# Down biases moved from the shared pairs to the last sums, and eight buffers for rows and for last sums

## The chip, the cores and the metric

The kernel runs on one core of one Trainium2 chip. The time is the device time of one execution in microseconds (us); lower is better. The core has a matrix engine (PE, with its weight loads shown apart as PEld), a vector engine (DVE), a scalar engine (ACT), a general engine (POOL, GpSimd), a queue engine that mostly issues transfers (SP), and 16 DMA engines that all queues share. Every engine works through its own instructions in order and waits on semaphores.

## The reference, cut to what matters

The whole model embeds images and text, adds an attention block, and ends with a mixture of experts. The change touches only the last step, for each token vector `xt` (32 x 153 tokens of 192 numbers):

```python
w_full = ...                      # [T, 16]: weights of the 4 picked experts, 0 for the others
up = silu(einsum('td,edh->teh', xt, Wu) + bu)
gt = einsum('td,edh->teh', xt, Wg) + bg
act = up * gt * w_full[:, :, None]
y = einsum('teh,ehd->td', act, Wd) + w_full @ bd
sh = silu(xt @ sWu + sbu) * (xt @ sWg + sbg)
y = y + sh @ sWd + sbd            # shared expert
out = h + y
```

The terms `w_full @ bd` and `sbd` are the down biases: one product of a token's 17 weights (16 experts, and a 1 for the shared expert) with a 17 x 192 table.

## The kernel before, in words

Tokens lie in 40 tiles of 128 rows (8 turns of 4 images, 5 tiles each; the fifth tile of a turn has 4 x 25 image rows that count). Three phases follow each other, with little overlap:

1. Embedding, attention and routing, turn by turn, in an order written out by hand (`ORDER`). Routing leaves the weights of each token in `wkeep` (17 columns, the last is 1.0), and POOL scatters each token's normalized row with its weights to four places of the DRAM table `xs`, sorted by expert (L769, 20 scatters for each turn). The normalized rows also go to DRAM unsorted (`xd`, L612).
2. 104 pairs of 128-row blocks (`SEQUENCE`): pairs 0 to 19 are "shared" (all tokens through the shared expert, rows from `xd`), pairs 20 to 103 are "expert" pairs (rows from `xs`). All pairs run the same software pipeline, whose loop stands in `block.tensor`: in step q PE transposes the rows of pair q+1 (`turn_rows`, L1358), multiplies pair q up (`up_gate`, L1586 to L1592), transposes the activations of pair q-1 (`turn_act`) and multiplies pair q-2 down (`down`, L1614 to L1617). ACT and DVE split the values in a high and a low float32r part between these steps. SP loads the rows of pair q into `xr[q % SLOTS_X]` (`load_pair`); it waits first until pair q - SLOTS_X is weighed (L656, L657). For an expert pair it also reads four numbers of a table into registers (L671), and issues two transfers (L674). With the shared pairs 6 to 9 SP also issues 16 copies that fill the ends of the experts' rows in `xs` (`init_rows`, L617 and L620). The result of a shared pair is added to `h2` in SBUF by DVE (L1313). The result of an expert pair is weighed by ACT (block 0, L953) and DVE (block 1, L1325) into `ysb`, and POOL scatters it to `ytok` in DRAM, four rows for each token (L789).
3. The last sums: once every row of `ytok` has landed, SP loads the four rows of every token of tile k into `yt[k % SLOTS_T]` (L687, or four pieces for a fifth tile, L691), DVE adds them up and adds `h2` (`add_up`, L1334 to L1336), and ACT issues the store to the output (L959, L962). SP loads tile k only when sum k - SLOTS_T is done (L683), and DVE writes `ot[k % SLOTS_T]` only when the store before has landed (L1332). PE and POOL have nothing to do here.

Before, the down biases are part of every shared pair: PE transposes the `wkeep` tiles of its two blocks (two transposes behind L1603), ACT copies them out of PSUM (`wt`, L939), and PE begins each of the two down products with a product of `wt` and the bias table `bdn` (L1614), in full float32 where its neighbours are float32r.

Of the kernel before, what the change touches and what calls it, by code (L numbers as in the profile page):

```python
# [15 lines left out]
ALU = mybir.AluOpType  # L16
# [4 lines left out]
P = 128  # L21
NB = 32
BB = 4
TURNS = NB // BB
# [5 lines left out]
TILES = BB + 1  # L30
D = 192
# [9 lines left out]
ES = E + 1  # L41
# [17 lines left out]
GROUPS = 1  # L59
GT = TURNS // GROUPS  # L60
TPG = GT * TILES
TOPK = 4
# [11 lines left out]
NTOK = TURNS * TILES * P  # L74
YTRASH = NTOK * TOPK
YROWS = YTRASH + GROUPS * 2 * E * P
SLOTS_X, SLOTS_Y, SLOTS_T = 6, 4, 4


WA_H, WA_L, WB, WD_H, WD_L, WCOLS = 0, 256, 512, 768, 960, 1152  # L80
# [21 lines left out]
NPAIR = len(SEQUENCE)  # L102
# [4 lines left out]

FIRST_SUM = TPG // 2 + PAIRS + 6
EARLY_SUMS = (GROUPS - 1) * TPG

INIT_ROWS = 6

# [27 lines left out]
def early_fusion(nc, patches, tokens, conv_w, conv_b, wq, wk, wv, wo, tok_const, params, post_w,  # L140
# [3 lines left out]
    with ctx:  # L144
        def sb(name, shape, dt=F32):
            return ctx.enter_context(nc.sbuf_tensor(name, shape, dt))
# [4 lines left out]
        bank = [ctx.enter_context(nc.psum_tensor(f"bank{i}", [P, 512], F32)) for i in range(8)]  # L151
# [37 lines left out]
        def sb1(name, shape, dt=F32):  # L189
# [85 lines left out]
        hl_h, hl_l = sb("hl_h", [P, 2, 4 * P], F32R), sb("hl_l", [P, 2, 4 * P], F32R)  # L275

        wb2 = sb("wb2", [DB + 2, ES, 2 * HID], F32R)
        wt = sb("wt", [ES, 2, 2 * P])
        glu, act_t = sb("glu", [P, 2, 2, HID]), sb("act_t", [P, 2, 2, HID])
        a_h, a_l = sb("a_h", [P, 2, 2 * P], F32R), sb("a_l", [P, 2, 2 * P], F32R)  # L280
        ysb = sb("ysb", [P, SLOTS_Y, 2, D])
# [18 lines left out]
            conv_done t_ready tproj_done qT_ready v_ready kdiag_ready iscore_done iprob_sub iprob_exp iprobT_done iprobT_act iprobT_dve  # L300
            ipv_done io_ready ioT_done io_act iout_done evT_done evT_ready embA_done embB_done h_ready
            nmr_ready xn_act xn_dve xT_done xT_act xT_dve y_done y_act y_dve ascore_done nbias_ready prob_ready pimg_ready
            pT_done pT_act pT_dve z_done z_act z_dve aout_done h2_ready nmr2_ready x2n_act x2n_dve dup_ready bug_ready bug_out wb_in wb_experts_in wt_ready xd_out0 xd_out1 xd_out2 xd_out3 xd_out4
            xd_out5 xd_out6 xd_out7
            x2_done x2_act x2_dve gate_done lsub_ready lexp_ready keep_ready order_ready ksum_ready pos_done slot_ready rank_ready
            scattered0 scattered1 scattered2 scattered3 cnt_done table_ready
            xr_in0 xr_in1 xr_in2 xr_in3 xr_in4 xr_in5 xt_done high_ready low_ready lowB_ready ug_done sl_ready act_ready at_done ah_ready al_ready dn_done y0_ready y1_ready
            yidx_ready y_out0 y_out1 y_out2 y_out3 yt_clear yt_in0 yt_in1 yt_in2 yt_in3 sum_ready
            out_stored0 out_stored1 out_stored2 out_stored3""".split()
        S = {n: sem(n) for n in names}  # L310

        def at(eng, name, count):
# [396 lines left out]
        def _(pool):  # L709
# [66 lines left out]
            pool.wait_ge(S["aout_done"], TILES * TURNS)  # L776
            pool.wait_ge(S["x2n_act"], 3 * TURNS)
            pool.wait_ge(S["x2n_dve"], 2 * TURNS)
            pool.memset(yt[:, :, :, :], 0.0).then_inc(S["yt_clear"], 1)

            def scatter(q):
# [16 lines left out]
        def _(act):  # L798
            def copy(dst, src, name):
                nc.scalar.copy(dst, src).then_inc(S[name], 1)  # L800
# [134 lines left out]
            def act_high(q):  # L935
                act.wait_ge(S["at_done"], q + 1)
                at(act, "dn_done", 2 * (q - 1))
                if SEQUENCE[q][0] == "shared":
                    copy(wt[:, q % 2, :], AT_[q % 2][0:ES, 2 * P:4 * P], "wt_ready")  # L939
                copy(a_h[:, q % 2, :], AT_[q % 2][:, 0:2 * P], "ah_ready")  # L940

            def weigh(q):
# [12 lines left out]
            def store_tile(k):  # L955
                turn, t = k // TILES, k % TILES
                act.wait_ge(S["sum_ready"], k + 1)
                if t < BB:
                    act.dma_start(out[turn * BB + t, IMG:SEQ, :], ot[:, k % SLOTS_T, :]).then_inc(S[f"out_stored{k % SLOTS_T}"], 16)  # L959
                else:  # L960
                    for j in range(BB):
                        act.dma_start(out[turn * BB + j, 0:IMG, :], ot[j * SLOT:j * SLOT + IMG, k % SLOTS_T, :])\  # L962
                            .then_inc(S[f"out_stored{k % SLOTS_T}"], 16)

            split_high(0)
            for q in range(NPAIR + 2):
                split_high(q + 1)
                if q < NPAIR:
                    gate_act(q)
                if 1 <= q <= NPAIR:  # L970
                    act_high(q - 1)
                if q >= 2:
                    weigh(q - 2)
                k = q - FIRST_SUM - 1
                if 0 <= k < EARLY_SUMS:
                    store_tile(k)
            for k in range(EARLY_SUMS, TURNS * TILES):
                store_tile(k)

        @block.vector  # L980
        def _(dve):
# [345 lines left out]
            def add_up(k):  # L1327


                dve.wait_ge(S[f"yt_in{k % SLOTS_T}"], 16 * TILE_LOADS[k])  # L1330
                if k >= SLOTS_T:
                    dve.wait_ge(S[f"out_stored{k % SLOTS_T}"], 16 * TILE_LOADS[k - SLOTS_T])  # L1332
                rows, o = yt[:, k % SLOTS_T, :, :], ot[:, k % SLOTS_T, :]
                own.link(v.tensor_tensor(rows[:, 0:2, :], rows[:, 0:2, :], rows[:, 2:4, :], ALU.add))  # L1334
                own.link(v.tensor_tensor(o, rows[:, 0, :], rows[:, 1, :], ALU.add))
                v.tensor_tensor(o, o, h2[:, k, :], ALU.add).then_inc(S["sum_ready"], 1)  # L1336

            split_low(0)
            for q in range(NPAIR + 2):
# [14 lines left out]
        def _(pe):  # L1354
            mm = nc.tensor.matmul

            def tr(dst, src):
                return nc.tensor.transpose(dst, src, ident[:, :])  # L1358
# [236 lines left out]
            def turn_act(q):  # L1595
                pe.wait_ge(S["act_ready"], q + 1)
                at(pe, "al_ready", q - 1)
                for j in range(2):
                    ins = tr(AT_[q % 2][:, j * P:(j + 1) * P], act_t[:, q % 2, j, :])
                kind, g, i = SEQUENCE[q]  # L1600
                if kind == "shared":
                    for j in range(2):
                        ins = tr(AT_[q % 2][0:ES, (2 + j) * P:(3 + j) * P], wkeep[:, g * TPG + 2 * i + j, :])  # L1603
                ins.then_inc(S["at_done"], 1)

            def down(q, w, w2):
                shared = SEQUENCE[q][0] == "shared"
                pe.wait_ge(S["ah_ready"], q + 1)
                pe.wait_ge(S["al_ready"], q + 1)
                for j, name in enumerate(("y0_ready", "y1_ready")):  # L1610
                    at(pe, name, q)
                    o, c = Y[j][:, 0:D], slice(j * P, (j + 1) * P)
                    if shared:
                        mm(o, wt[:, q % 2, c], bdn[0:ES, :], start=True, stop=False)  # L1614
                    mm(o, a_h[:, q % 2, c], w[j](WD_H, WD_L), start=not shared, stop=False)  # L1615
                    mm(o, a_l[:, q % 2, c], w[j](WD_H, WD_L), start=False, stop=False)  # L1616
                    mm(o, a_h[:, q % 2, c], w[j](WD_L, WCOLS), start=False, stop=True).then_inc(S["dn_done"], 1)  # L1617

# [2 lines left out]
            for q in range(NPAIR + 2):  # L1621
                turn_rows(q + 1)
                if q < NPAIR:
                    up_gate(q, *regs[q])
                if q + 1 < NPAIR:
                    regs[q + 1] = weights_at(q + 1)
                if 1 <= q <= NPAIR:
                    turn_act(q - 1)
                if q >= 2:
                    down(q - 2, *regs.pop(q - 2))  # L1630


_ORDER = ["patches", "tokens", "conv_w", "conv_b", "wq", "wk", "wv", "wo", "tok_const", "params", "post_w",
# [108 lines left out]
```

## Time and profile before

| | |
|---|---|
| median of 3 runs | 878.48 us (877.9, 878.48, 886.39) |
| the profiled execution | 875.53 us, of which the span from the first to the last instruction is 873.7 us |
| PE busy | 677.6 us (78%) |
| PE weight loads | 587.2 us (67%) |
| DVE busy | 563.1 us (64%) |
| ACT busy | 334.7 us (38%) |
| POOL busy | 461.5 us (53%) |
| mean granted TensorE clock | 0.869 of full speed |
| DMA | 113.22 MB, mean 130 GB/s |

Times in the trace count from the first instruction. Shares of the whole span say little here, since the three phases have different limits: the first runs up to about 454 us, the pairs up to about 786 us, the last sums from 793 us on. SP has no busy share; its work shows as issues and waits.

### The profile page before, as it was taken

To read this page: it belongs to the slowest core of one execution; us is meant where nothing else is said; L and a number is where in the kernel's file an instruction comes from. 1 tells how busy PE (TensorE), PEld (TensorE's weight loads), DVE (VectorE), ACT (ScalarE), POOL (GpSimd) and SP (SyncE) were. 2 spreads that over 40 slices of the span, in tenths; PEclk is the share of its full clock that TensorE was granted. 3 is DMA by queue.
4 is the path that set the end of the run, shared out by engine and by line. 5 is a ranking of instruction groups with operands and counts; after the bars stand their busy time and mean duration, and the time that the engine had idled before them with its cause. 6 is when DMAs were issued, how large, how long until landed. Compare 5 with 4: busy or idle time off the path is not lost.

```text
span 873.7 us, 17818 instructions
## 1 busy us (share of the span) xinstructions
PE 677.6 (78%) x4616; PEld 587.2 (67%) x4616; DVE 563.1 (64%) x2223; ACT 334.7 (38%) x824; POOL 461.5 (53%) x696
## 2 busy tenths in 40 slices
PE   3768998898989898968559999998888988980000
PEld 3556877696968686847448888888888888970000
DVE  2744576767677777664475556777777777774655
ACT  0306351444444444322123344555555555550000
POOL 7784999471727172717577101666666666661000
PEclk8959997889899989886669999999999999995555
DMA  5300000343434331313577223555555555546785
GB/s 161 106 2 19 19 31 1 136 144 100 139 111 147 108 125 52 117 44 116 145 207 255 71 62 95 162 174 164 164 167 157 175 164 164 167 126 205 239 262 179
DMA packets 71274, 113.22 MB, mean 130 GB/s; under 512 B 12208, under 2 KB 55128, under 8 KB 70904
## 3 DMA queue, kind: packets, MB, share of 16 engines
q1 hardware_dynamic: 48842, 67.60, 26.2%
q0 software_dynamic: 16768, 40.72, 13.3%
q10 hardware_dynamic: 5568, 3.76, 1.4%
q8 instruction: 42, 0.69, 0.4%
q14 instruction: 54, 0.44, 0.2%
HBM read 61.78 MB, written 51.65 MB: 130 GB/s over the span
## 4 chain that ended last, share of the span: by engine, by line
PE 51%; DMA 15%; DVE 14%; SPq 7%; issue 7%; ACT 4%; DVEq 1%; POOL 0%; POOLq 0%; ACTq 0%
PE bank L1358 10%; DMA xr<-xs 7%; DMA yt<-ytok 6%; SPq L671 3%; PE bank L1418 3%; PE bank L1400 3%; PE bank L1496 3%; PE bank L1497 2%; PE bank L1461 2%; PE bank L1614 2%; PE bank L1462 2%; SPq L674 2%; PE bank L1436 2%; PE bank L1615 2%; PE bank L1592 2%
## 5 line engine op out<-in xcount | busy, mean ns | idle before, releaser
L789 POOL DMA_INDIRECT ytok<-ysb,yidx x168 | 161.1, 959 | 147.3 <-DVE yidx L1322 110.4
L769 POOL DMA_INDIRECT xs<-rowbuf,slot_i x160 | 157.4, 984 | 149.5 <-DVE slot_i L1231 102.4
L1293 DVE TENSOR_TENSOR hl_l<-bank,hl_h 128x256 fp32r<-128x256 f32 x208 | 77.6, 415 | 51.6 <-ACT hl_h L800 47.5
L800 ACT CAST hl_h<-bank 128x512 fp32r<-128x512 f32 x104 | 61.0, 587 | 92.3 <-PE bank L1358 90.8
L1358 PE MATMUL bank<-ident,xr 128*128 128x128 f32 x416 | 66.3, 283 | 23.6 <-DMA xr<-xs 23.3
L1586 PE MATMUL bank<-wx,hl_h 128*128 (+1 forms) x208 | 67.7, 326 | 0.0
L1615 PE MATMUL bank<-wx,a_h 128*128 (+1 forms) x208 | 66.5, 320 | 0.4 <-ACT ysb L953 0.2
L1358 PEld LDWEIGHTS bank<-ident,xr 128*128 128x128 f32 x416 | 45.2, 143 | 31.2 <-DMA xr<-xs 30.5
L932 ACT ACTIVATE glu<-bank 128x256 f32<-128x256 f32 x104 | 39.9, 384 | 67.2 <-PE bank L1592 66.0
L1590 PE MATMUL bank<-wx,hl_l 128*128 (+1 forms) x208 | 58.8, 283 | 3.3 <-DVE hl_l L1293 3.3
L1299 DVE TENSOR_TENSOR act_t<-bank,glu 128x256 f32<-128x256 f32 x104 | 44.1, 424 | 26.6 <-ACT glu L932 25.4
L1592 PE MATMUL bank<-wb,hl_l 66*128 (+1 forms) x208 | 59.4, 286 | 0.0
L1588 PE MATMUL bank<-wx,hl_h 128*128 (+1 forms) x208 | 58.8, 283 | 0.0
L1587 PE MATMUL bank<-wx,hl_h 128*128 (+1 forms) x208 | 58.7, 282 | 0.0
L1617 PE MATMUL bank<-wx,a_h 128*128 (+1 forms) x208 | 57.3, 275 | 0.0
L1616 PE MATMUL bank<-wx,a_l 128*128 (+1 forms) x208 | 56.9, 273 | 0.0
L1615 PEld LDWEIGHTS bank<-wx,a_h 128*128 128x128 f32 x208 | 39.2, 189 | 13.0 <-issue 10.1
L1305 DVE TENSOR_TENSOR a_l<-bank,a_h 128x256 fp32r<-128x256 f32 x104 | 43.3, 417 | 5.2 <-ACT a_h L800 5.1
L1334 DVE TENSOR_TENSOR yt<-yt 128x384 f32<-128x384 f32 x40 | 22.2, 554 | 32.6 <-DMA yt<-ytok 28.4
L1590 PEld LDWEIGHTS bank<-wx,hl_l 128*128 128x128 f32 x208 | 39.5, 190 | 3.6 <-DVE hl_l L1293 3.6
L953 ACT ACTIVATE ysb<-bank,xr 128x192 f32<-128x192 f32 x84 | 35.3, 421 | 14.6 <-PE bank L1617 9.6
L1358 PE MATMUL bank<-ident,act_t 128*128 128x128 f32 x208 | 40.8, 277 | 0.1
(382 smaller groups left out, 1905.7 us busy)
## 6 DMA issues: line engine op xcount, KB each, us to landing
xr<-xs SPq DMA_DIRECT2D x168, 144.0 KB
yt<-ytok SPq DMA_DIRECT2D x32, 384.0 KB
xd<-rowbuf SPq DMA_DIRECT2D x8, 640.0 KB, 3.6
xr<-xd SPq DMA_DIRECT2D x20, 256.0 KB
patch_sb<-in_patches_dram SPq DMA_DIRECT2D x8, 384.0 KB, 4.3
out_dram<-ot ACTq DMA_DIRECT2D x32, 96.0 KB
ytok<-ysb,yidx POOLq DMA_INDIRECT x168
xs<-rowbuf,slot_i POOLq DMA_INDIRECT x160
```

Source lines behind the costliest of these rows:

```text
L769: pool.indirect_dma_start(out=xs[turn // GT], in_=rowbuf[turn % 2][:, t, :], in_offset=None, out_offset=bass.IndirectOffsetOnAxis(ap=slot_ ...
L789: pool.indirect_dma_start(out=ytok, in_=ysb[:, n % SLOTS_Y, j, :], in_offset=None, out_offset=bass.IndirectOffsetOnAxis(ap=yidx[:, n % SLO ...
L800: nc.scalar.copy(dst, src).then_inc(S[name], 1)
L1293: v.tensor_tensor(hl_l[rows, q % 2, cols], XT[q % 2][rows, cols], hl_h[rows, q % 2, cols].bitcast(F32), ALU.subtract)\
L1358: return nc.tensor.transpose(dst, src, ident[:, :])
L1586: mm(o, high[:, A], w[j](WA_H, WA_L), start=True, stop=False)
L1587: mm(o, high[:, A], w[j](WA_L, WB), start=False, stop=False)
L1588: mm(o, high[:, B], w[j](WB, WD_H), start=False, stop=False)
L1590: mm(o, low[:, A], w[j](WA_H, WA_L), start=False, stop=False)
L1592: ins = mm(o, low[0:DB + 2, B], w2[j], start=False, stop=True)
L1615: mm(o, a_h[:, q % 2, c], w[j](WD_H, WD_L), start=not shared, stop=False)
L1617: mm(o, a_h[:, q % 2, c], w[j](WD_L, WCOLS), start=False, stop=True).then_inc(S["dn_done"], 1)
```

## The change

Two things are changed together. The down biases leave the shared pairs: PE computes them after the last pair, in ten groups of four tiles (four transposes of `wkeep`, one copy by ACT, four products into PSUM banks 0 to 5, two tiles to a bank), and DVE adds the bias of tile k as a fourth operation of `add_up`. And there are eight buffers instead of six for the rows of pairs (`SLOTS_X`) and eight instead of four for the tiles of the last sums, `yt` and `ot` (`SLOTS_T`). The larger buffers reach into memory that the first phase still uses, so POOL's memset of `yt` (L779) now also waits until the rows of all turns have landed in `xd` and `xs`.

```diff
-SLOTS_X, SLOTS_Y, SLOTS_T = 6, 4, 4
+SLOTS_X, SLOTS_Y, SLOTS_T = 8, 4, 8
+BT = 4
-        wt = sb("wt", [ES, 2, 2 * P])
+        wt = sb("wt", [ES, 2, BT * P])
@@ POOL
             pool.wait_ge(S["x2n_dve"], 2 * TURNS)
+            for turn in range(TURNS):
+                pool.wait_ge(S[f"xd_out{turn}"], 16)
+            for k in range(2 * GROUPS):
+                pool.wait_ge(S[f"scattered{k}"], 16 * TPG * TOPK // 2)
             pool.memset(yt[:, :, :, :], 0.0).then_inc(S["yt_clear"], 1)
@@ ACT
             def act_high(q):
-                if SEQUENCE[q][0] == "shared":
-                    copy(wt[:, q % 2, :], AT_[q % 2][0:ES, 2 * P:4 * P], "wt_ready")
                 copy(a_h[:, q % 2, :], AT_[q % 2][:, 0:2 * P], "ah_ready")
...
+            def token_weights(n):
+                if n >= TURNS * TILES // BT:
+                    return
+                act.wait_ge(S["wkeepT_done"], n + 1)
+                at(act, "bias_done", 2 * (n - 1))
+                copy(wt[:, n % 2, :], AT_[n % 2][0:ES, :], "wkeepT_ready")
+
+            token_weights(0)
+            token_weights(1)
             for k in range(EARLY_SUMS, TURNS * TILES):
+                if k % BT == 0:
+                    token_weights(k // BT + 2)
                 store_tile(k)
@@ DVE, add_up
-                v.tensor_tensor(o, o, h2[:, k, :], ALU.add).then_inc(S["sum_ready"], 1)
+                own.link(v.tensor_tensor(o, o, h2[:, k, :], ALU.add))
+                dve.wait_ge(S["bias_done"], 2 * (k // BT) + k % BT // 2 + 1)
+                b = bank[(k // 2) % 6]
+                v.tensor_tensor(o, o, b[:, k % 2 * D:(k % 2 + 1) * D], ALU.add).then_inc(S["sum_ready"], 1)
@@ PE, turn_act
-                kind, g, i = SEQUENCE[q]
-                if kind == "shared":
-                    for j in range(2):
-                        ins = tr(AT_[q % 2][0:ES, (2 + j) * P:(3 + j) * P], wkeep[:, g * TPG + 2 * i + j, :])
@@ PE, down
-                    if shared:
-                        mm(o, wt[:, q % 2, c], bdn[0:ES, :], start=True, stop=False)
-                    mm(o, a_h[:, q % 2, c], w[j](WD_H, WD_L), start=not shared, stop=False)
+                    mm(o, a_h[:, q % 2, c], w[j](WD_H, WD_L), start=True, stop=False)
@@ PE, after the last pair
+            def turn_weights(n):
+                if n >= TURNS * TILES // BT:
+                    return
+                at(pe, "wkeepT_ready", n - 1)
+                for t in range(BT):
+                    ins = tr(AT_[n % 2][0:ES, t * P:(t + 1) * P], wkeep[:, n * BT + t, :])
+                ins.then_inc(S["wkeepT_done"], 1)
+
+            turn_weights(0)
+            pe.wait_ge(S["y0_ready"], NPAIR)
+            pe.wait_ge(S["y1_ready"], NPAIR)
+            for n in range(TURNS * TILES // BT):
+                turn_weights(n + 1)
+                pe.wait_ge(S["wkeepT_ready"], n + 1)
+                at(pe, "sum_ready", BT * (n - 2))
+                for t in range(BT):
+                    k = n * BT + t
+                    ins = mm(bank[(k // 2) % 6][:, k % 2 * D:(k % 2 + 1) * D], wt[:, n % 2, t * P:(t + 1) * P], bdn[0:ES, :], start=True, stop=True)
+                    if t % 2:
+                        ins.then_inc(S["bias_done"], 1)
```

## Rows read from the trace of the kernel before

**Rows 1.** Busy time of each engine in stretches, then TensorE clock, DMA share, GB/s

```profile
454.00:538.00 84.00, 83.93 (x573) 68.34 (x573) 46.14 (x123) 32.46 (x82) 22.30 (x22) 1.00 0.40 124
...
552.00:777.00 225.00, 203.12 (x1650) 191.27 (x1650) 165.02 (x525) 124.72 (x300) 142.93 (x150) 1.00 0.55 166
...
793.00:873.70 80.70, 0.00 (x0) 0.00 (x0) 48.97 (x120) 0.00 (x0) 0.00 (x0) 0.50 0.73 233
```

**Rows 2.** Timeline of DVE, two shared pairs: start us, us, line, operation

```profile
499.68 0.36 DVE L1313 TENSOR_TENSOR h<-bank,h 128x192 f32<-128x192 f32 x1
...
503.80 0.36 DVE L1313 TENSOR_TENSOR h<-bank,h 128x192 f32<-128x192 f32 x1
```

**Rows 3.** Timeline of all engines, expert pairs, from 630 us

```profile
632.85 0.60 PE L1358 MATMUL bank<-ident,xr 128*128 128x128 f32 x4
...
635.35 0.60 PE L1358 MATMUL bank<-ident,xr 128*128 128x128 f32 x4
635.35 0.96 POOL L789 DMA_INDIRECT ytok<-ysb,yidx  x1 [0.30 <-issue]
```

**Rows 4.** SP's table reads of line L671 between 560 and 776 us

```profile
L671 SPq TENSOR_LOAD <-table x71: 295/307/611, 561.3 to 773.1; - x71
```

**Rows 5.** Waits between 560 and 780 us: us in total, times, longest

```profile
PEld bank L1358 <- DMA xr<-xs: 28.6, 37, 1.8
```

**Rows 6.** SP's own waits between 560 and 776 us

```profile
SPq L314 <- DVE ysb L1325: 26.1, 45, 1.8
```

**Rows 7.** Waits between 793 and 873.7 us

```profile
DVE yt L1334 <- DMA yt<-ytok: 28.4, 11, 9.6
DVE yt L1334 <- DMA out_dram<-ot: 4.2, 7, 2.0
```

**Rows 8.** Costliest groups by line, with shapes: count, busy us, mean ns

```profile
L1614 PE MATMUL bank<-bdn,wt 17*128 17x192 f32 x80 | 23.5, 373 | 0.0
...
L1336 DVE TENSOR_TENSOR ot<-ot,h 128x192 f32<-128x192 f32 x40 | 14.3, 358 | 1.4
...
L1313 DVE TENSOR_TENSOR h<-bank,h 128x192 f32<-128x192 f32 x40 | 14.3, 357 | 13.5 <-PE bank L1617 13.4
```

**Rows 9.** Timeline of SP's issues between 454 and 482 us

```profile
454.19 0.52 SPq L620 DMA_DIRECT2D xs<-in_init_in_dram  x1
459.62 0.38 SPq L664 DMA_DIRECT2D xr<-xd  x1
...
474.68 5.91 SPq L664 DMA_DIRECT2D xr<-xd  x3
```

**Rows 10.** The chain of waits, whole span, in order of time

```profile
474.68 5.11 DMA xr<-xd
...
775.18 2.34 DMA xr<-xs
777.57 0.66 PE bank L1358 x4
...
790.38 2.31 DMA ytok<-ysb,yidx
792.85 2.92 DMA yt<-ytok
```

**Rows 11.** Timeline of PE from 524.5 us, transposes of pair 20

```profile
525.24 0.60 PE L1358 MATMUL bank<-ident,xr 128*128 128x128 f32 x4
```

**Rows 12.** Timeline of SP from 513 us, first expert loads

```profile
519.54 8.69 SPq L674 DMA_DIRECT2D xr<-xs  x6
```

**Rows 13.** The memset of line L779

```profile
L779 POOL MEMSET yt<- x1: 2686/2686/2686, 480.2 to 480.2; 128x3072 f32 x1
```

**Rows 14.** Timeline of the last sums, from 784 us

```profile
803.49 0.56 DVE L1334 TENSOR_TENSOR yt<-yt 128x384 f32<-128x384 f32 x1 [1.95 <-DMA yt<-ytok]
...
804.75 0.55 DVE L1334 TENSOR_TENSOR yt<-yt 128x384 f32<-128x384 f32 x1
```

**Rows 15.** Timeline of the end, from 869.2 us

```profile
870.66 1.37 ACTq L962 DMA_DIRECT2D out_dram<-ot  x4
```

More of the change, by code:

```diff
@@ L109 @@
 EARLY_SUMS = (GROUPS - 1) * TPG
+BT = 4
+assert GROUPS == 1
 INIT_ROWS = 6
@@ L302, in early_fusion @@
             nmr_ready xn_act xn_dve xT_done xT_act xT_dve y_done y_act y_dve ascore_done nbias_ready prob_ready pimg_ready
-            pT_done pT_act pT_dve z_done z_act z_dve aout_done h2_ready nmr2_ready x2n_act x2n_dve dup_ready bug_ready bug_out wb_in wb_experts_in wt_ready xd_out0 xd_out1 xd_out2 xd_out3 xd_out4
+            pT_done pT_act pT_dve z_done z_act z_dve aout_done h2_ready nmr2_ready x2n_act x2n_dve dup_ready bug_ready bug_out wb_in wb_experts_in wkeepT_done wkeepT_ready bias_done xd_out0 xd_out1 xd_out2 xd_out3 xd_out4
             xd_out5 xd_out6 xd_out7
@@ L306, in early_fusion @@
             scattered0 scattered1 scattered2 scattered3 cnt_done table_ready
-            xr_in0 xr_in1 xr_in2 xr_in3 xr_in4 xr_in5 xt_done high_ready low_ready lowB_ready ug_done sl_ready act_ready at_done ah_ready al_ready dn_done y0_ready y1_ready
-            yidx_ready y_out0 y_out1 y_out2 y_out3 yt_clear yt_in0 yt_in1 yt_in2 yt_in3 sum_ready
-            out_stored0 out_stored1 out_stored2 out_stored3""".split()
+            xr_in0 xr_in1 xr_in2 xr_in3 xr_in4 xr_in5 xr_in6 xr_in7 xt_done high_ready low_ready lowB_ready ug_done sl_ready act_ready at_done ah_ready al_ready dn_done y0_ready y1_ready
+            yidx_ready y_out0 y_out1 y_out2 y_out3 yt_clear yt_in0 yt_in1 yt_in2 yt_in3 yt_in4 yt_in5 yt_in6 yt_in7 sum_ready
+            out_stored0 out_stored1 out_stored2 out_stored3 out_stored4 out_stored5 out_stored6 out_stored7""".split()
         S = {n: sem(n) for n in names}
@@ L1599, in turn_act @@
                     ins = tr(AT_[q % 2][:, j * P:(j + 1) * P], act_t[:, q % 2, j, :])
-                kind, g, i = SEQUENCE[q]
-                if kind == "shared":
-                    for j in range(2):
-                        ins = tr(AT_[q % 2][0:ES, (2 + j) * P:(3 + j) * P], wkeep[:, g * TPG + 2 * i + j, :])
                 ins.then_inc(S["at_done"], 1)
             def down(q, w, w2):
-                shared = SEQUENCE[q][0] == "shared"
                 pe.wait_ge(S["ah_ready"], q + 1)
```

## The prediction

> **What bounds the kernel now.** I read the busy time by stretches first. In the pairs PE carries the span: 83.93 us busy of 84.00 in the shared pairs, 203.12 of 225.00 in the expert pairs; in the last sums it does nothing, DVE is 48.97 of 80.70 us busy and the DMA engines 0.73 [rows 1]. So there are three questions: how long is a shared pair, what makes PE miss 22 us among the expert pairs, and what stops the last sums, where neither DVE nor the DMA engines are full.
>
> A shared pair takes 503.80 - 499.68 = 4.12 us [rows 2]. An expert pair that waits for nothing takes 635.35 - 632.85 = 2.50 us [rows 3], with the same products except those of the biases. Over a long stretch it takes more: SP reads the table once for each pair, 71 times between 561.3 and 773.1 us, so 211.8 / 70 = 3.03 us [rows 4]. The waits name the cause: PE stood 37 times, 28.6 us in all, for rows from `xs` [rows 5]. SP in turn waited 26.1 us for `ysb` [rows 6], for that is what tells it that a buffer of `xr` is free. So the loop is: block weighed, SP issues, rows land, PE transposes; six buffers make it a little too short, by 28.6 / 37 = 0.77 us a time.
>
> In the last sums DVE waited 28.4 us for `yt` and 4.2 us for stores of `ot` [rows 7]; both are buffer loops of four tiles.
>
> **The change, part by part.** I follow one time after another from the trace of before.
>
> *Bias work out of the shared pairs.* Gone are two transposes, two products and ACT's copy for each pair. The products' rows say 373 ns each and 80 of them for 40 products [rows 8], but they are full float32 beside float32r, so I take the difference of whole pairs instead: 4.12 - 2.50 = 1.62 us. That a pair without them runs in 2.50 is what expert pairs show, where DVE has more to do than in a shared pair (moving indices), not less. From below the saving is bounded by the busy rows alone, 23.5 / 20 = 1.2 us a pair.
>
> *Where the shared pairs start to gain.* Pairs up to 5 are loaded early, but 6 to 9 stand behind SP's sixteen copies. In the trace SP finished its first four copies at 454.7, then sat until 459.62 before it could load pair 6, and from there worked without a pause through to the load of pair 9 at 474.68 [rows 9]. With eight buffers pair 6 needs no free buffer: its load slides to 454.8, and the rest, which is SP's own work, slides with it by 4.8 us, to 469.9. The load of pair 9 landed 5.11 us after its issue, at 479.8, and PE took it at once [rows 10]. The range for landing is 2.3 (a row of `xs` later in the same view) to 5.1; the DMA engines are still busy with scatters, so I take 4.6 and put pair 9 at 474.5. PE alone, 1.62 us sooner for each of the six pairs before, would be there at 470, so here SP's copies take the place of PE as the bound, for some 4 us. PE half idle may also lose clock; I leave that to the range (up to 3 us).
>
> *To the first expert load.* Before, pair 20 was transposed at 525.24 [rows 11], so pair 18 at 517.0, and SP issued the first expert rows at 519.54 [rows 12], 2.54 us behind it, when pair 14 was weighed. With eight buffers it waits for pair 12, two pairs earlier: pair 16 is at 474.5 + 7 x 2.50 = 492.0, the issue at 494.5. The scatters into `xs` are issued by 480, when POOL's memset begins [rows 13], and do not hold it.
>
> *The expert pairs.* With two more buffers a load has two pair times, 5.0 us, more, against a shortage of 0.77 us (1.8 at the longest). These stalls go. What is late next is SP itself. Its own work for a pair is the time less its waits: (211.8 - 26.1) / 70 = 2.65 us; slow table reads are part of it (307 ns in the middle, up to 611) [rows 4]. That is more than PE's 2.50 and POOL's 2 x (0.96 + 0.30) = 2.52 [rows 3]. SP starts 7.5 us ahead of PE (2.9 of it for issue and landing), loses 0.15 us a pair, and is the bound from about the thirtieth expert pair on. So the last load is issued 83 x 2.65 + 0.5 = 220.5 us after the first, at 715.0, against 775.18 [rows 10]; the transposes follow 2.39 us later as before, at 717.4.
>
> *To the first tile of the last sums.* From the last transposes to the first issue of `yt` were 792.85 - 777.57 = 15.28 us, most of it POOL's last scatters and their landing [rows 10]. Unchanged: 732.7.
>
> *The last sums.* A tile costs DVE 804.75 - 803.49 = 1.26 us now [rows 14]. The fourth operation has the shape of L1313, 357 ns out of PSUM [rows 8], and about 40 ns for the link: 1.66 us. Forty tiles want 66.4 us, more than the DMA engines need (0.73 x 80.7 = 59 us [rows 1]). With eight tiles in flight DVE should set the pace. The phase: 2.9 us to the first landing [rows 10], 39 x 1.66 = 64.7, the last tile 1.7, its store until the end 873.7 - 870.66 = 3.0 [rows 15]: 72.4 against 80.85. End at 805.1. The bounds are 72 (all landings hidden) and 81 (no landing sooner), nearer to the first because what was waited for is a buffer.
>
> The VectorE: DVE Perf Modes page of the Trainium skill (The TRN2 errata) gives 58 cycles of fixed cost for a VectorE operation out of SBUF and 120 out of PSUM. By that rule the bias, read from PSUM, would cost 65 ns a tile more and the whole 2.6 us more. The trace does not agree: L1313 out of PSUM takes 357 ns, L1336 of the same shape out of SBUF takes 358 [rows 8].
>
> *What costs nothing.* PE's ten groups: the first two are computed while POOL's last scatters go out and land, later ones run two groups, over 13 us of DVE time, ahead, and even at half clock (the last sums run at 0.50 [rows 1]) four products take 8 x 0.373 x 2 = 6 us by their rows [rows 8], less than DVE's 6.6 for four tiles. Were that cover gone, each group would add its 6 us, 60 in all. ACT's copy before each fourth store (about 0.6 us) delays a store with eight `ot` buffers behind it. POOL's memset took 2.7 us at 480.2 [rows 13]; doubled, and some 3 us later for the landing, it ends by 489, while POOL's first scatter of results comes after 510.
>
> *Sum.* Span 805.1, and 1.83 us around it as in the profiled execution: 806.9. That execution lies 0.34% under the median of 878.48, so the forecast is 810.
>
> **Rivals.**
>
> *PE stays the bound of the expert pairs.* If SP's slow spells came from the same disturbances as its waits, it would keep 2.5. Then the last transposes are at 474.5 + 94 x 2.50 = 709.5, POOL's 2.52 adds a little: 8 us less, 802. Against it: the 2.65 already leaves out the waits.
>
> *The last sums stay with the transfers.* Loads and stores share the engines; if eight loads in flight only queue behind each other and delay the stores, the phase keeps its 80.85 us: 819. For it: DVE waited 28.4 us for landings [rows 7], and the share is already 0.73. The DMA: Bandwidth & Descriptors page of the Trainium skill (Issuing engines are not separate DMA queues) speaks for this rival: transfers of all engines end on the same 16 DMA engines and interleave. The trace agrees with the rule, but also shows over a quarter of them free.
>
> *The shortage stays.* If landings lengthened by as much as the buffers give, pairs would keep 3.03 us: pair 20 at 502.0, the last transposes at 753.5, 36 us over the forecast, 846. It would take landings 5 us longer at a DMA share of 0.55 [rows 1]. That the eight buffers do not do what they say is this case.
>
> *Slower than before.* The scatters keep four `ysb` buffers. Loads that come earlier compete with scattered rows, and once a scatter lands later than four pairs after its block is weighed, ACT and DVE wait in order, and behind them sit the splits that PE needs. A scatter now lands 2.31 us after its issue begins [rows 10], four pairs are 10 us. The gain of shared pairs and last sums, 23 + 8 us, is eaten only when a pair takes (777.6 + 8 - 502) / 83 = 3.4 us or more; at 3.5 the time would be 885.
>
> **How the numbers follow.** Forecast 0.55, PE-bound 0.15, last sums with the transfers 0.17, shortage stays wholly or half 0.09, slower 0.02, the rest for shared pairs that gain less than said. The range takes in the first three with their bounds, 3 us for the clock and the lower bound of the bias saving (8 us): 796 to 830. A change within 1% (8.8 us) is what measuring this kernel can't tell from none. Faster 0.96, same 0.02, slower 0.02.
>
> **What would show it.** Shared pairs 2.5 us apart from pair 10 on, pair 9 near 474.5; SP's waits among the expert pairs nearly gone, with PE waiting for `xs` still, in short waits, because SP issues late; first `yt` load near 733; DVE busy over 90% in the last sums, tiles 1.66 us apart, no long wait for `yt`. The forecast is wrong if SP keeps waiting for `ysb`, if shared pairs stop at 3 us or more on ACT or DVE, if DVE waits for `bias_done`, or if `yt` lands in bursts.

## The result, and the profile after

The kernel with the change takes 815.53 us (median of 4 runs, 812.75 to 818.75), the kernel before 882.43 beside it (877.9 to 887.06): a ratio of 0.924, 95% interval [0.917, 0.932]. The forecast was 810, from 796 to 830. The profiled execution took 812.75 us, the shortest of the four, with a span of 811.0 against 873.7. Two executions of the kernel before in the second set of runs fell into a slower state of the chip: they are in its median of 880.84 below, and in no ratio.

Read first where the 62.7 us of span went. The timelines of both kernels give the same four marks:

| mark, us from the start | before | forecast | after |
|---|---|---|---|
| pair 20 (first expert pair) transposed | 525.24 | 502.0 | 502.29 |
| last pair transposed | 777.57 | 717.4 | 721.75 |
| first `yt` issue | 792.85 | 732.7 | 736.89 |
| end | 873.7 | 805.1 | 811.0 |

So 22.9 us came up to pair 20, mostly in the shared pairs, 32.9 among the expert pairs (252.33 to 219.46), 0.1 between them and the sums, and 6.7 in the last sums (80.85 to 74.1).

Busy time by stretches, after (columns as in [rows 1]):

```profile
473.00:476.00 3.00, 2.75 (x13) 2.75 (x14) 0.75 (x2) 0.59 (x1) 2.39 (x3) 0.53 1.04 359
...
482.00:502.00 20.00, 20.00 (x179) 20.00 (x178) 16.25 (x48) 9.93 (x26) 5.10 (x1) 1.00 0.36 97
...
540.00:710.00 170.00, 165.40 (x1402) 160.81 (x1401) 140.08 (x447) 105.38 (x255) 122.32 (x128) 1.00 0.61 186
735.00:811.00 76.00, 28.02 (x88) 20.78 (x88) 62.13 (x160) 4.03 (x7) 0.38 (x1) 0.51 0.77 249
```

PE misses 4.6 us in 170 among the expert pairs, where it missed 21.9 in 225, and DVE is busy 62 of 76 us in the last sums. The timeline of SP around the copies answers [rows 9], that of PE [rows 10] and [rows 11]:

```profile
453.19 0.58 SPq L667 DMA_DIRECT2D xr<-xd  x1
455.36 2.67 SPq L623 DMA_DIRECT2D xs<-in_init_in_dram  x4
458.13 0.52 SPq L667 DMA_DIRECT2D xr<-xd  x1
460.24 2.67 SPq L623 DMA_DIRECT2D xs<-in_init_in_dram  x4
463.02 0.51 SPq L667 DMA_DIRECT2D xr<-xd  x1
465.11 3.32 SPq L623 DMA_DIRECT2D xs<-in_init_in_dram  x4
468.54 22.73 SPq L667 DMA_DIRECT2D xr<-xd  x11
495.33 4.31 SPq L677 DMA_DIRECT2D xr<-xs  x4
```

```profile
473.25 1.12 PE L1377 MATMUL bank<-ident,xr 128*128 128x128 f32 x4 [3.25 <-DMA xr<-xd]
477.31 0.61 PE L1377 MATMUL bank<-ident,xr 128*128 128x128 f32 x4
479.83 0.60 PE L1377 MATMUL bank<-ident,xr 128*128 128x128 f32 x4
...
502.29 0.60 PE L1377 MATMUL bank<-ident,xr 128*128 128x128 f32 x4
...
721.75 0.60 PE L1377 MATMUL bank<-ident,xr 128*128 128x128 f32 x4
```

The loads of pairs 6 to 9 are 4.9 to 5.5 us apart, with four copies between each two, and PE stands 3.25 us for pair 9. It pays for the pause once more: the same transposes take 1.12 us instead of 0.60, the granted clock is 0.53 for 3 us (the 1.2 GHz level), and pair 9 lasts 4.06 us. From 477.31 on pairs are 2.50 us apart.

SP among the expert pairs, after: its table reads, then all its waits from 500 to 710 us, then the largest wait of PE's weight loads for rows in that stretch. These answer [rows 4], [rows 6] and [rows 5]:

```profile
L674 SPq TENSOR_LOAD <-table x84: 293/304/616, 493.4 to 716.7; - x84
```

```profile
SPq L674 <- ACT ysb L958: 2.6, 10, 0.3
...
PEld bank L1377 <- DMA xr<-xs: 7.0, 14, 1.2
```

SP reads a table every (716.7 - 493.4) / 83 = 2.69 us and hardly waits for `ysb` any more, 2.6 us in all in place of 26.1. Where SP waits for nothing, its own work should be what sets 2.69; the run with two table numbers tests that.

The last sums, after, in the timeline and the waits from 730 us on (compare [rows 14] and [rows 7]):

```profile
739.75 0.56 DVE L1350 TENSOR_TENSOR yt<-yt 128x384 f32<-128x384 f32 x1 [9.60 <-DMA yt<-ytok]
740.35 0.36 DVE L1351 TENSOR_TENSOR ot<-yt 128x192 f32<-128x192 f32 x1
740.74 0.36 DVE L1352 TENSOR_TENSOR ot<-ot,h 128x192 f32<-128x192 f32 x1
741.13 0.35 DVE L1355 TENSOR_TENSOR ot<-ot,bank 128x192 f32<-128x192 f32 x1
741.40 0.55 DVE L1350 TENSOR_TENSOR yt<-yt 128x384 f32<-128x384 f32 x1
...
806.18 0.55 DVE L1350 TENSOR_TENSOR yt<-yt 128x384 f32<-128x384 f32 x1
```

```profile
DVE yt L1350 <- DMA yt<-ytok: 11.2, 3, 9.6
```

Four operations, 1.65 us, then the next tile without a pause; beside the first landing (9.6 us) DVE waited 1.6 us. Tiles are (806.18 - 739.75) / 39 = 1.70 us apart.

### The profile page after: what moved, and what is told of

It reads as the page before. It is cut to its first block, busy times and chain, and to the rows that moved or that the text cites. A ratio compares the mean times of both kernels' runs of the same rounds, so it can differ in the third digit from the quotient of the medians.

```text
span 811.0 us, 17901 instructions
## 1 busy us (share of the span) xinstructions
PE 666.9 (82%) x4616; PEld 590.0 (73%) x4616; DVE 573.5 (71%) x2263; ACT 332.9 (41%) x814; POOL 464.0 (57%) x696
## 4 chain that ended last, share of the span: by engine, by line
PE 46%; DVE 12%; DMA 11%; POOL 10%; SPq 10%; issue 7%; ACT 3%; ACTq 0%; POOLq 0%; DVEq 0%
PE bank L1377 10%; DMA yt<-ytok 5%; SPq L674 3%; SPq L677 3%; DMA xr<-xs 3%; PE bank L1437 2%; PE bank L1419 2%; PE bank L1515 2%; PE bank L1480 2%; PE bank L1516 2%; POOL TS L380 2%; PE bank L1611 2%; PE bank L1605 2%; PE bank L1607 2%; PE bank L1606 2%
## 5 line engine op out<-in xcount | busy, mean ns | idle before, releaser
L1627 PE MATMUL bank<-wx,a_h 128*128 (+1 forms) x208 | 63.9, 307 | 0.4 <-ACT ysb L958 0.2
L1629 PE MATMUL bank<-wx,a_h 128*128 (+1 forms) x208 | 57.5, 276 | 0.0
L1661 PE MATMUL bank<-bdn,wt 17*128 17x192 f32 x80 | 25.5, 484 | 28.9 <-ACT wt L807 28.9
L1661 PEld LDWEIGHTS bank<-bdn,wt 17*128 17x128 f32 x80 | 20.8, 284 | 32.9 <-ACT wt L807 32.4
```

Source lines behind the costliest of these rows:

```text
L1627: mm(o, a_h[:, q % 2, c], w[j](WD_H, WD_L), start=True, stop=False)
```

## The experiments

Every kernel starts from the kernel after unless it says otherwise. Medians are of 4 runs; the ratio is to the kernel before on the same chip (its medians there, below the first row: 880.84 for four kernels, 881.18 for the next four, 882.06 for the last four). The ratio is the one of the measurement, and can differ by up to 0.004 from the quotient of the two medians. "Pairs" is the time from pair 20's transposes to the last pair's over 83, "tiles" the distance of the last sums' tiles, "sums" the time from the first `yt` issue to the end. The first phase moves by some us from one execution to the next (pair 20 came at 498.5 to 510.4 us, 505.2 in the mean, in the eleven profiled kernels whose first twenty pairs do the same work), so a cause is read from these inner distances and not from medians 2 or 3 us apart.

| kernel | median | ratio, 95% interval | pairs | tiles | sums |
|---|---|---|---|---|---|
| after, the first time | 815.53 | 0.924 [0.917, 0.932] | 2.64 | 1.70 | 74.1 |
| after, again | 817.84 | 0.931 [0.923, 0.939] | 2.67 | 1.68 | 73.2 |
| six row buffers | 857.44 | 0.973 [0.964, 0.983] | 3.05 | 1.76 | 76.2 |
| four tile buffers | 830.85 | 0.947 [0.938, 0.955] | 2.63 | 2.05 | 87.5 |
| buffers alone | 844.06 | 0.963 [0.955, 0.970] | 2.66 | 1.65 | 71.6 |
| one addition | 811.28 | 0.922 [0.915, 0.928] | 2.65 | 1.69 | 72.2 |
| two table numbers | 807.77 | 0.915 [0.908, 0.922] | 2.53 | 1.74 | 75.6 |
| `h2` by PE | 818.93 | 0.929 [0.923, 0.936] | 2.63 | 1.71 | 73.9 |
| two numbers, `h2` by PE | 804.14 | 0.911 [0.904, 0.918] | 2.52 | 1.73 | 74.9 |
| whole fifth tiles | 813.2 | 0.924 [0.917, 0.931] | 2.66 | 1.65 | 72.1 |
| one addition, whole fifth tiles | 797.12 | 0.905 [0.898, 0.913] | 2.63 | 1.30 | 57.3 |
| two numbers, whole fifth tiles | 810.26 | 0.921 [0.914, 0.927] | 2.53 | 1.68 | 72.9 |
| the same, `h2` by POOL | 806.11 | 0.912 [0.904, 0.920] | 2.53 | 1.50 | 66.6 |

### The parts of the change, one at a time

The kernel after once more, as the measure for the three beside it. 

> The changed kernel itself, once more, as the mark for the runs beside it. Expected 812 to 819 us; the first expert rows issued at about 495 us, the first tile of the last sums at about 737 us.

It took 817.84 us, 2.3 us more than the first time. In the profiled execution pair 20 came 5.4 us later (507.67), and no inner distance differs by more than 2 us: a difference of this size lies in no part of the change.

Six row buffers:

```diff
-SLOTS_X, SLOTS_Y, SLOTS_T = 8, 4, 8
+SLOTS_X, SLOTS_Y, SLOTS_T = 6, 4, 8
```

> Six buffers for the rows of pairs, everything else as changed. My theory (the buffers' loop sets the pace of expert pairs with six, SP's own work with eight): expert pairs go back to about 3.0 us, the last transposes to about 754 us instead of 722, the last sums stay as they are, time 845 us. The rival (the gain of the expert pairs came from pairs freed of the bias work, not from buffers): expert pairs stay near 2.65 us, time within 5 us of 815.

SP's largest wait between 510 and 770 us:

```profile
SPq L317 <- DVE ysb L1341: 30.6, 42, 3.0
```

SP waits again for blocks to be weighed, 30.6 us over 42 times, and the pairs are 3.05 us apart as before the change ([rows 4]: 3.03). The median is 39.6 us over that of the kernel after, and 12 us over the expectation. Between the two profiled executions the loss is 44.1 us: 32 among the expert pairs (253.5 against 221.4), 9 ahead of pair 20 (516.64 against 507.67; SP could load pair 6 only at 466.00, against 457.04) and 3 in the sums. With six buffers the shortage is real and not an effect of the biases.

Four tile buffers:

```diff
-SLOTS_X, SLOTS_Y, SLOTS_T = 8, 4, 8
+SLOTS_X, SLOTS_Y, SLOTS_T = 8, 4, 4
```

> Four buffers for the tiles of the last sums, everything else as changed. My theory (with four the loop of load, sums and next load sets the pace, with eight DVE does): up to the first tile nothing moves, the last sums take 84 us instead of 74, since the added operation of 0.4 us now lies in the loop, time 824 us. The rival (transfers set the pace in both): last sums 75 us or less, time 815 us.

The sums took 87.5 us, 14 more than with eight and 3.5 over the expectation; the median is 7 us over it; the pairs did not change. A fourth operation is 40 x 0.39 = 15.6 us of DVE's time. With four buffers 6.7 us of it show, since the kernel before, with three operations, took 80.85.

The buffers alone: the kernel before with `SLOTS_X` and `SLOTS_T` at 8 and the memset's waits, the bias products still in the shared pairs and three additions for a tile.

```diff
-SLOTS_X, SLOTS_Y, SLOTS_T = 6, 4, 4
+SLOTS_X, SLOTS_Y, SLOTS_T = 8, 4, 8
@@ POOL, ahead of the memset
+            for turn in range(TURNS):
+                pool.wait_ge(S[f"xd_out{turn}"], 16)
+            for k in range(2 * GROUPS):
+                pool.wait_ge(S[f"scattered{k}"], 16 * TPG * TOPK // 2)
```

> The biases back in the shared pairs, eight buffers of both kinds kept. My theory: shared pairs 4.12 us again, pair 20 transposed at 525 us, but the expert pairs still at SP's 2.7 us, last transposes at about 737 us instead of 722; the last sums lose their fourth operation and fall to the transfers' pace, 66 us instead of 74; time 820 us. The rival (the moved bias is nearly the whole gain, buffers little): 850 us or more.

It took 844.06 us, 24 over the expectation. The ratio to before is 0.963, and the kernel after lies 26 us lower still. Shared pairs are 4.12 us apart here (482.75 for pair 9, 528.10 for pair 20), so the 1.62 us a pair is what the biases cost there, as the prediction had it. Two things of my expectation were wrong. SP runs at its own 2.66 us a pair from the first expert pair on; its early start seems to be worth no more than the eight buffers hold. And with three operations, which DVE does in 1.26 us [rows 14], tiles are 1.65 us apart and the sums take 71.6 us, not 66. Something other than DVE holds them there, and the next runs are about that.

### What SP's 2.69 us are made of

SP reads four numbers of the table for each expert pair and uses two. This kernel reads two:

```diff
-                _, regs = nc.values_load_multi_w_load_instructions(table[g][i:i + 1, 0:4], engines=[ENG.SP],
+                _, regs = nc.values_load_multi_w_load_instructions(table[g][i:i + 1, 2:4], engines=[ENG.SP],
...
-                    sp.dma_start(dst[:, j, :], xs[g][bass.ds(regs[2 + j], P), :]).then_inc(S[f"xr_in{q % SLOTS_X}"], 16)
+                    sp.dma_start(dst[:, j, :], xs[g][bass.ds(regs[j], P), :]).then_inc(S[f"xr_in{q % SLOTS_X}"], 16)
```

> SP reads the two table numbers that it uses instead of four, everything else as changed; two register reads with their bounds checks, 0.5 us, go from its queue for each expert pair. My theory (SP's own work sets the pace of the expert pairs at 2.7 us): pairs fall to PE's 2.50 or POOL's 2.53 us, last transposes 12 us earlier, time 804 us. The rival (SP is only late because buffers come free late, or PE's own pipeline keeps 2.65): no change beyond 3 us.

SP's register operations for the table, in the kernel after, and then with its table reads here:

```profile
L674 SPq FUSED_REGOPS  x336: 147/150/159, 493.8 to 717.8; - x168
```

```profile
L674 SPq FUSED_REGOPS  x168: 147/152/159, 498.3 to 708.3; - x168
...
L674 SPq TENSOR_LOAD <-table x84: 463/479/780, 497.8 to 707.5; - x84
```

SP's largest wait here among the expert pairs, and the busy time of a stretch of them:

```profile
SPq L317 <- DVE ysb L1341: 19.2, 43, 0.9
```

```profile
520.00:700.00 180.00, 180.00 (x1568) 178.43 (x1567) 156.78 (x499) 117.18 (x285) 135.68 (x142) 1.00 0.65 196
```

The largest idle times ahead of POOL's scatters there, 520 to 700 us:

```profile
POOL ytok L796 <- issue: 32.7, 107, 0.3
...
POOL ytok L796 <- ACT ysb L958: 8.9, 29, 0.3
```

Four register operations a pair have become two. The pairs fall to 2.53 us (209.85 us from pair 20 to the last, against 219.46), SP waits for buffers again, and PE is busy 180.00 of 180.00 us. So SP's own work was the bound, and 9.6 us are what it cost among the pairs. The expectation was 12.

What stopped the saving there is next to be read. It is POOL: the 180 us of the stretch hold 142 scatters, one every 1.27 us. That is the 0.96 us of a scatter and the 0.30 that stand ahead of each; but for one wait of 1.6 us POOL is never idle for longer. Two scatters for each pair make 2.53 us. PE alone would run at 2.50; its busy share of 100% does not tell the two apart. POOL's delay also shows behind the pairs: from the last transposes to the first `yt` issue 17.0 us pass in all four kernels with two numbers, against 15.1 to 15.8 in the others, so 1.8 of the 9.6 us are lost again. This is read from rows; no run takes work from POOL.

The table read itself got longer, 479 ns in the middle for two numbers against 304 for four. Since SP now waits, that costs nothing here. Whether it comes from the count or from the place in the table (the read now begins at number 2, not 0) is open.

### What sets the pace of the last sums

One addition for each tile, so that DVE needs some 0.4 us. The kernel leaves out three of the four rows and `h2`, so its sums are not those of the reference. 

> Computation left out: of the four operations of each last sum only one is kept (first row plus bias), so DVE needs some 0.4 us a tile and the loads and stores set the pace alone. If DVE sets the pace of the changed kernel (1.66 us a tile), the tiles come at 1.5 us or faster and the last sums shrink from 74 to about 62 us, time 805 us. The rival, from the run with the biases in the pairs (three operations, and still 1.65 us a tile): the transfers need 1.6 us themselves, last sums 70 us or more, time within 4 us of the changed kernel's.

```diff
-                own.link(v.tensor_tensor(rows[:, 0:2, :], rows[:, 0:2, :], rows[:, 2:4, :], ALU.add))
-                own.link(v.tensor_tensor(o, rows[:, 0, :], rows[:, 1, :], ALU.add))
-                own.link(v.tensor_tensor(o, o, h2[:, k, :], ALU.add))
...
-                v.tensor_tensor(o, o, b[:, k % 2 * D:(k % 2 + 1) * D], ALU.add).then_inc(S["sum_ready"], 1)
+                v.tensor_tensor(o, rows[:, 0, :], b[:, k % 2 * D:(k % 2 + 1) * D], ALU.add).then_inc(S["sum_ready"], 1)
```

With a quarter of DVE's operations the tiles are 1.69 us apart. So the transfers, which I had put at 59 us for forty tiles, want 40 x 1.69 = 67.6 by themselves. DVE's timeline shows which:

```profile
750.89 0.35 DVE L1352 TENSOR_TENSOR ot<-yt,bank 128x192 f32<-128x192 f32 x1 [0.87 <-DMA yt<-ytok]
751.85 0.35 DVE L1352 TENSOR_TENSOR ot<-yt,bank 128x192 f32<-128x192 f32 x1 [0.60 <-DMA yt<-ytok]
755.62 0.35 DVE L1352 TENSOR_TENSOR ot<-yt,bank 128x192 f32<-128x192 f32 x1 [3.42 <-DMA yt<-ytok]
...
760.32 0.35 DVE L1352 TENSOR_TENSOR ot<-yt,bank 128x192 f32<-128x192 f32 x1 [0.85 <-DMA yt<-ytok]
764.48 0.35 DVE L1352 TENSOR_TENSOR ot<-yt,bank 128x192 f32<-128x192 f32 x1 [3.80 <-DMA yt<-ytok]
```

A tile comes mostly about 1.2 us after the one before it, except every fifth, which takes 2.8 to 4.2 over the whole phase (3.77 and 4.16 here). The fifth tile of a turn is loaded in four pieces of 25 rows.

PE adds `h2` to the bias in PSUM, and DVE has three operations again:

```diff
-                own.link(v.tensor_tensor(o, o, h2[:, k, :], ALU.add))
...
-                    ins = mm(bank[(k // 2) % 6][:, k % 2 * D:(k % 2 + 1) * D], wt[:, n % 2, t * P:(t + 1) * P], bdn[0:ES, :], start=True, stop=True)
+                    o = bank[(k // 2) % 6][:, k % 2 * D:(k % 2 + 1) * D]
+                    mm(o, wt[:, n % 2, t * P:(t + 1) * P], bdn[0:ES, :], start=True, stop=False)
+                    ins = mm(o, ident[:, :], h2[:, k, :], start=False, stop=True)
```

> The sum with h2 is made on PE, as a second float32 product (identity times h2) into the bank of the bias, so that DVE has three operations again; everything else as changed. If DVE sets the pace of the last sums: tiles at 1.5 us, 6 to 8 us less. If the transfers do: 1.65 us a tile, 0 to 2 us less.

> Both: two table reads on SP and h2 added on PE. They lie in different phases, so the gains should add: 804 us less what the run with h2 on PE gains alone.

The largest wait of the first one's last sums:

```profile
DVE yt L1350 <- DMA yt<-ytok: 26.3, 12, 10.2
```

Neither has faster sums (1.71 and 1.73 us a tile). Against 11.2 us in 3 times in the kernel after, DVE waited 26.3 in 12: its spare time turned into waiting for transfers. PE is busy 62.45 of 65 us there (745 to 810 us), but DVE never waited for it. The second keeps the gain of SP's shorter work and no other.

The fifth tile loaded whole; its 28 rows between the pieces are filled in the first phase by 8 small transfers, which the cut leaves out. The stores of a fifth tile stay in four pieces.

```diff
-                if t < BB:
-                    sp.dma_start(dst, src).then_inc(S[f"yt_in{k % SLOTS_T}"], 16)
-                else:
-                    for j in range(BB):
-                        rows = slice(j * SLOT, j * SLOT + IMG)
-                        sp.dma_start(dst[rows], src[rows]).then_inc(S[f"yt_in{k % SLOTS_T}"], 16)
+                sp.dma_start(dst, src).then_inc(S[f"yt_in{k % SLOTS_T}"], 16)
```

> The kernel after, but the fifth tile of each turn is loaded whole (128 rows) in one transfer in place of four pieces of 25 rows; the 28 rows between the pieces are filled beforehand by 8 small transfers in the first phase. Theory (the four small pieces hold up the last sums, and with them gone DVE's four operations rule): tiles 1.65 us apart without a wait for yt after the first, last sums 71 to 72 us from the first yt issue against 74, time 2 to 3 us under the kernel after. Rival (the bytes of loads and stores set the pace): 12% more rows to load for every fifth tile, tiles 1.70 us or more apart, time the same or up to 2 us longer. The small transfers of the first phase may cost up to 1 us for either.

> As the run with one addition for each tile (the other three rows of ytok and h2 are left out of the sums, so part of the computation is missing), with the fifth tile loaded whole in one transfer. DVE needs 0.4 us for a tile here, so only transfers can set the pace. Theory (the small pieces held up that run's sums at 1.69 us a tile, where full tiles followed each other after 1.2 us and each fifth one after some 3 us more): tiles 1.2 to 1.3 us apart, last sums 72.2 - 39 x 0.4 = 56 us, time about 795. Rival (the bytes set the pace: the pieces only take the place of what the engines do anyway): tiles 1.65 to 1.75 us apart, last sums 72 or more, time about 812.

With all four operations DVE waits for one landing only, the first, and tiles are 1.65 us apart; the median gives no difference that these runs can tell. With one addition the long gaps before every fifth tile are gone. DVE's wait in the first, a stretch of DVE's timeline in the second, the second's busy time, and its waits for stores:

```profile
DVE yt L1351 <- DMA yt<-ytok: 9.7, 1, 9.7
```

```profile
748.33 0.35 DVE L1353 TENSOR_TENSOR ot<-yt,bank 128x192 f32<-128x192 f32 x1 [0.87 <-DMA yt<-ytok]
749.53 0.35 DVE L1353 TENSOR_TENSOR ot<-yt,bank 128x192 f32<-128x192 f32 x1 [0.85 <-DMA yt<-ytok]
750.74 0.35 DVE L1353 TENSOR_TENSOR ot<-yt,bank 128x192 f32<-128x192 f32 x1 [0.85 <-DMA yt<-ytok]
```

```profile
738.00:796.00 58.00, 28.96 (x88) 21.72 (x88) 13.98 (x40) 4.03 (x7) 0.00 (x0) 0.50 0.92 337
```

```profile
DVE ot L1353 <- DMA out_dram<-ot: 21.9, 20, 2.9
```

Tiles 1.30 us apart, sums 57.3 us in place of 72.2, DMA share 0.92, though more rows are loaded. So the cut of the transfer, not its bytes, held the sums at 1.69. What is left above 1.2 is mostly three waits for stores, 1.49, 2.83 and 2.88 us long. They fall on tiles 17, 22 and 27, counted from 0, whose `ot` buffers had held the fifth tiles 9, 14 and 19: their stores still go out in four pieces.

Why four pieces cost that much is not shown. The DMA: Bandwidth & Descriptors page of the Trainium skill has a rule that I did not weigh (Why a DMA increments its semaphore by 16 and not by 1): a transfer from SP's or ACT's queue runs on the largest number of engines, up to 16, that divides its row count, and on the lowest-numbered ones. By it 128 rows go to 16 engines, 8 rows each, and 25 rows to 5 engines, so that four pieces lay 20 rows on each of the same five; an estimate from the rule is then 4 x 8 + 20 = 52 rows for a turn on those against 40, a ratio of 1.30. The measured ratio is the same, 1.69 / 1.30 = 1.30, though the 1.30 us still hold the waits for stores. Which engines took the pieces no trace here shows. The busy time of the two long gaps above, and then of a stretch of whole tiles, does not show idle engines:

```profile
752.20:755.60 3.40, 3.26 (x10) 2.70 (x11) 0.01 (x1) 0.09 (x1) 0.00 (x0) 0.50 1.07 301
...
760.70:764.40 3.70, 2.58 (x10) 1.54 (x8) 0.00 (x0) 0.00 (x0) 0.00 (x0) 0.50 0.97 300
```

```profile
750.00:755.00 5.00, 4.13 (x14) 2.85 (x12) 1.08 (x4) 0.57 (x1) 0.00 (x0) 0.50 1.04 402
```

The DMA share is 1.07 and 0.97 in the gaps and 1.04 with whole tiles, but only 300 GB/s move in place of 402. So the engines were counted as busy and moved less. Loads of other tiles in flight can fill a share, so this doesn't refute the rule, but it doesn't bear it out either. Pieces of 32 rows were not tried; they would part the row count from the number of transfers.

Both together, with SP reading two numbers, and then with `h2` added by POOL to the first row of a tile as soon as it has landed:

```diff
+            for k in range(TURNS * TILES):
+                pool.wait_ge(S[f"yt_in{k % SLOTS_T}"], 16 * (k // SLOTS_T + 1))
+                row = yt[:, k % SLOTS_T, 0, :]
+                pool.tensor_tensor(row, row, h2[:, k, :], ALU.add).then_inc(S["h2_in"], 1)
@@ DVE
+                dve.wait_ge(S["h2_in"], k + 1)
-                own.link(v.tensor_tensor(o, o, h2[:, k, :], ALU.add))
```

> The kernel after, where SP reads only the two numbers of the table that it uses for an expert pair, and the fifth tiles are loaded whole. Expert pairs 2.53 us apart as in the run with the reads alone (first to last expert transposes 210 us). In that run tiles were 1.74 us apart. Theory (small pieces): tiles 1.65 us apart, DVE without waits, last sums 71.5 us, time about 804. Rival (bytes): tiles 1.74 or more, time 808 to 810.

> As the run before, and the idle POOL adds h2 to the first row of each tile as soon as it has landed, so that DVE has three operations for a tile, 1.26 us. If the small pieces held up the sums and POOL's addition (about 1 us for 128 x 192, estimated from its rows) runs beside DVE: tiles 1.3 us apart, last sums 57 us, time about 790. If the bytes set the pace: tiles 1.7 us apart, time 804 to 808. If POOL and DVE slow each other down on their common way to SBUF: DVE's operations longer than in the kernel after, tiles between 1.5 and 1.9.

The first took 810.26 us, as its rival said (808 to 810), but its inner distances lie nearer to its theory: tiles 1.68 us apart, sums 72.9 for 71.5. In the second POOL saves 6.3 us of the sums (66.6 against 72.9), not the 16 of the first case of the expectation; it is the third case. The costliest groups of its last sums say why; in the kernel after the first two of DVE's operations took 553 and 358 ns:

```profile
L807 POOL TENSOR_TENSOR yt<-yt,h 128x192 f32<-128x192 f32 x40 | 27.8, 695 | 31.1 <-DMA yt<-ytok 31.1
L1356 DVE TENSOR_TENSOR yt<-yt 128x384 f32<-128x384 f32 x40 | 25.2, 631 | 13.0 <-POOL yt L807 13.0
...
L1357 DVE TENSOR_TENSOR ot<-yt 128x192 f32<-128x192 f32 x40 | 19.8, 496 | 1.4
L1360 DVE TENSOR_TENSOR ot<-ot,bank 128x192 f32<-128x192 f32 x40 | 14.1, 353 | 1.4
```

Both operations with two SBUF operands are longer, by 78 and 138 ns; the one that reads a PSUM bank keeps its 353. The three together are 1.48 us, near the 1.50 of a tile. The SBUF — State Buffer page of the Trainium skill (Who interferes with whom) says that a VectorE instruction with two SBUF inputs and a GpSimd instruction that reads SBUF exclude each other. The rows agree.

Of the kernels that leave nothing out, the four in which SP reads two numbers have medians of 804.14 to 810.26 us, the others with eight buffers and the moved biases 813.2 to 818.93. Which of the four is best these runs can't tell.

## Why the prediction was right, and where its terms were off

*Shared pairs.* The mechanism was right, 2.50 us a pair. That pair 20 came within 0.3 us (502.29 for 502.0) is luck: in eleven profiled kernels with the same work it came at 505.2 in the mean. Inside, two small errors cancel. In this execution SP's copies came sooner than in the one that I had read, and load 9 was issued 1.4 us earlier (468.54 for 469.9), and pair 9 came at 473.25 for 474.5; pair 9 at the low clock then took back 1.6 us (4.06 us long), which the prediction had left to its range. That copies take PE's place as the bound for a few pairs is seen in the wait of 3.25 us, and the run with the buffers alone shows the other half: there PE, at 4.12 us a pair, hides them.

*Expert pairs.* The mechanism was right and one size was off. The shortage of buffers is gone (2.6 us of SP's waits), and SP's own work is late next; reading two numbers in place of four showed it. The step of the prediction that was mis-sized is "Its own work for a pair is the time less its waits: (211.8 - 26.1) / 70 = 2.65 us". It measured 2.69, and 83 x 0.04 = 3.3 us is the most of what the forecast lacks; why the cycle less its waits came out 0.04 short is not settled. That PE would stay the bound, at 2.50, is refuted; with SP out of the way POOL's 2.53, the prediction's 2.52, is next. The shortage that stays is refuted too, and so is the slower rival.

*From the last pair to the last sums.* 15.14 us, forecast 15.28.

*Last sums.* 74.1 us for 72.4. "With eight tiles in flight DVE should set the pace" holds in the kernel after, where DVE waited 1.6 us beside the first landing, but the comparison behind it was wrong. I set 66.4 us of DVE against 59 of transfers, taking the DMA share for the whole need; the transfers want 67.6 (one addition: 1.69 us a tile), and DVE alone runs at 1.65 (whole fifth tiles). So there was no margin, and that the sums came out near the forecast is in part luck. With both so near, taking either away gives 2 us at most; only both together give more. The rival of transfers was nearly as true as the forecast, only its price of 81 us was wrong: that was the time of four buffers. The fourth addition cost 2.5 us net (74.1 against 71.6 for the buffers alone), since without it the transfers hold the tiles at 1.65. The sign "DVE busy over 90%" holds only without the ends of the phase: 54.75 of 60 us from 745 to 805, 62.13 of 76 in the whole.

*Costs put at nothing.* They were. In PE's timeline at 747.86 us the eight records of four products overlap and took 2.92 us, not the 6 of the prediction, and with the four transposes (1.04 us at 750.71) a group is 3.9 us beside DVE's 6.6 for four tiles. DVE never waited for them. The memset took 5.24 us from 481.9.

*Bias out of PSUM.* L1355 took 354 ns against 357 for L1352 out of SBUF, as in [rows 8].

*The level.* The span is 5.9 us over the forecast: 0.3 at pair 20, 4.1 among the expert pairs, 1.7 in the last sums, less 0.2 between them. The step from the profiled execution to the median came out at 0.34% again, by luck: in the second measurement the profiled execution lay over its median (819.26 against 817.84).

## What to carry to other kernels

When buffers take away an engine's waits, the next bound is that engine's own work between the waits: take the time of its cycle less its waits, and look at whether each of its instructions is needed. Here two unused numbers of a table, read by an engine that only issues transfers, cost 9.6 us among the pairs, of which the bound behind it, POOL, took back 1.8.

Before moving work onto an engine of a load-and-add loop, measure what the transfers need without that engine. A mean DMA share under one does not say how much the transfers have left: here four small pieces in every fifth tile held the pace at 1.69 us in place of 1.30, while the mean share was 0.78.

## What the hardware showed that I had not expected

- Four loads of 25 rows of 3 KB held up the stream far longer than one of 128 rows that carries more bytes (gaps of 2.8 to 4.2 us against 1.2), and in the two longest the DMA share was near one but 300 GB/s moved in place of 402.
- SP's read of two numbers of a table took 479 ns in the middle, that of four 304.
- A pause of 3.25 us ahead of pair 9 was followed by 3 us at a granted clock of 0.53, and a pair of 4.06 us in place of 2.50.
- POOL's additions lengthened DVE's with two SBUF operands, of 192 numbers from 358 to 496 ns in the mean, and left the one out of PSUM at 353.
- In the last sums DVE's addition out of PSUM took 354 ns, that out of SBUF 357.
